# Rotary half-swap by transfers instead of matmuls, aggregated statistics, and a new order of work on every engine

### What is the reference?

```python
x = x + ln(attn(ln(x)))        # random-feature attention, rotary on q and k, 16 heads of 8
x = x + ln(ffn(ln(x)))         # time mixing with the token before, gate, squared relu
x = x + ln(recurrence(ln(x)))  # 32 states, h = lam * h + bu along the sequence
x = x + ln(moe(ln(x)))         # router, 8 experts (top 2), one shared expert

def rot(t):                                   # rotary: pairs of channels
    t1, t2 = ts[..., 0::2], ts[..., 1::2]
    re = t1 * cos - t2 * sin
    im = t1 * sin + t2 * cos
def _layernorm(x, eps=1e-05):
    return (x - mean(x)) / sqrt(var(x) + eps)
```

### Which lines change?

The swapped projections are dropped. ScalarE copies the plain product from PSUM to SBUF, two transfers per product exchange odd and even partitions, and VectorE multiplies and adds from SBUF. The small operations of the statistics become bn_aggr. The normalisations ahead of mixing, recurrence and router, which `normalise` did on VectorE, are done by `normalise_act` on ScalarE. Most of the loads are issued from ScalarE's queue. Every engine has a new order: fill and drain are written out call by call and no longer follow rounds, and the steady round is rearranged (ScalarE's silu table warm-up moves from ahead of chunk 0 to behind chunk 12). The diff, cut to its core:

```diff
-            dve.wait_ge(seen, 4 * b + 1)
-            s = stats[:, par, :, :]
-            dve.tensor_tensor(m[:, par, :, 2], s[:, :, 1], s[:, :, 4], ALU.subtract).then_inc(seen, 1)
...
+            dve.wait_ge(seen, b + 1)
+            for i in range(TPB):
+                ins = dve.bn_aggr(m[:, par, i, :], stats[:, par, i, :])
+            ins.then_inc(done, 1)
...
         def a_products_pe(pe, b, n):
-            m = 2 - 2 * n
-            plain, swapped = a_banks(b)[1 + n]
+            m = 1 - n
+            k = a_banks(b)[1 + n]
...
-            pe.matmul(banks[swapped][:, :], wqkv_sb[:, (m + 1) * D:(m + 2) * D], xta[:, :],
-                      start=True, stop=True).then_inc(a_qs, 1)
...
         def a_cat_dve(dve, b, n):
...
-            dve.tensor_tensor(rot[:, 1, :], banks[swapped][:, :], cst[:, C_SIN + pos:C_SIN + pos + TB],
+            dve.wait_ge(a_swap[n], 2 * 16 * (b + 1))
+            dve.tensor_tensor(swapped[:, n, :], swapped[:, n, :], cst[:, C_SIN + pos:C_SIN + pos + TB],
                               ALU.mult).then_inc(a_rot, 1)
...
+        def a_raw_act(act, b, n):
+            act.wait_ge(a_q, 2 * b + n + 1)
...
+            act.activation(linear(b, n), banks[a_banks(b)[1 + n]][:, :], ACT.Copy).then_inc(a_raw, 1)
+
+        def a_swap_sp(sp, b, n):
+            sp.wait_ge(a_raw, 2 * b + n + 1)
+            after(sp, a_catr, 2 * b + n - 1)
+            sp.dma_start(swapped[0:P:2, n, :], linear(b, n)[1:P:2, :]).then_inc(a_swap[n], 16)
+            sp.dma_start(swapped[1:P:2, n, :], linear(b, n)[0:P:2, :]).then_inc(a_swap[n], 16)
...
-            for i in range(-LF, 0):
-                fill(i)
-            for i in range(0, NB - LQ):
-                steady(i)
-            for i in range(NB - LQ, NB + 1):
-                drain(i)
+            fill()
+            for i in range(12):
+                steady(i)
+            drain()
```

More of the change, by code:

```diff
@@ L139, in bank_pe @@
         def bank_pe(pe, k):
-            if k in emptied:
-                after(pe, emptied[k][0], emptied[k][1])
+            for s, n in emptied.get(k, ()):
+                after(pe, s, n)
         def blocks(n):
@@ L263, in build @@
         q_lin, q_sq = sb("q_lin", [P, 2, TB]), sb("q_sq", [P, 2, TB])
-        rot = sb("rot", [P, 2, TB])
+        rot = sb("rot", [P, TB])
+        swapped = sb("swapped", [P, 2, TB])
+        a_raw = sem("a_raw")
+        a_swap = [sem("a_swap_k"), sem("a_swap_q")]
         vals = sb("vals", [P, TPB, D])
@@ L273, in build @@
         den = dx
+        used_dx = []
         ot_sb = sb("ot_sb", [P, TB])
@@ L463, in a_divide_dve @@
             dve.wait_ge(a_od, NG * (b + 1))
-            after(dve, b_xk, blocks(b - LQ + LB + 1))
+            for s, n in used_dx:
+                after(dve, s, n)
+            used_dx[:] = [(a_on, b + 1)]
             dve.reciprocal(den[:, :], banks[0][:, :]).then_inc(a_den, 1)
@@ L571, in b_mix_dve @@
             after(dve, b_xk, b)
-            after(dve, a_on, blocks(b - LB + LQ))
+            for s, n in used_dx:
+                after(dve, s, n)
+            used_dx[:] = [(b_xk, b + 1)]
             dve.tensor_tensor(dx[:, :], xs[:, par, 1:TB + 1], xs[:, par, 0:TB], ALU.subtract).then_inc(b_dx, 1)
@@ L972, in x_ystats_dve, with together, load_x @@
             stats(dve, nx, b, lambda i: yx[:, i * P:(i + 1) * P], X.ybn, X.ymv)
-        def together(eng, fill, steady, drain):
-            for i in range(-LF, 0):
-                fill(i)
-            for i in range(0, NB - LQ):
+        def together(fill, steady, drain):
+            fill()
+            for i in range(12):
                 steady(i)
-            for i in range(NB - LQ, NB + 1):
-                drain(i)
+            drain()
+        def load_x(eng, b0, b1, done):
+            eng.dma_start(xres[:, b0 * TB:b1 * TB].rearrange("p (c t d) -> p (c t) d", c=b1 - b0, t=TPB),
+                          x[b0:b1].rearrange("c (t p) d -> p (c t) d", p=P)).then_inc(done, 16)
         block = ctx.enter_context(nc.Block())
@@ L998, in _, with load_up, store @@
             sp.dma_start(scl_sb[:, :], scl).then_inc(l_attn, 16)
[L999 to L1012, removed]
+            load_x(sp, 1, 2, l_x[1])
+            def load_up():
+                sp.wait_ge(s_wsplit, 2)
+                sp.dma_start(wstage[:, :], wu).then_inc(l_up, 16)
+            def store(b):
                 sp.wait_ge(X.xa, b + 1)
@@ L1015, in _, with fill, steady, drain @@
                              blk(xres, b).rearrange("p (t d) -> p t d", t=TPB)).then_inc(s_out, 16)
+            def fill():
+                a_swap_sp(sp, 0, 0)
+                a_swap_sp(sp, 0, 1)
+                a_swap_sp(sp, 1, 0)
+                a_swap_sp(sp, 1, 1)
+                a_swap_sp(sp, 2, 0)
+                a_swap_sp(sp, 2, 1)
+                load_up()
+                a_swap_sp(sp, 3, 0)
+                a_swap_sp(sp, 3, 1)
+                a_swap_sp(sp, 4, 0)
+                a_swap_sp(sp, 4, 1)
+                a_swap_sp(sp, 5, 0)
+                a_swap_sp(sp, 5, 1)
+            def steady(i):
+                if has(i + 6):
+                    a_swap_sp(sp, i + 6, 0)
+                if has(i - 2):
+                    store(i - 2)
+                if has(i + 6):
+                    a_swap_sp(sp, i + 6, 1)
+            def drain():
+                store(10)
+                store(11)
+                store(12)
+                store(13)
+                store(14)
+                store(15)
+            together(fill, steady, drain)
             sp.wait_ge(s_out, 16 * NB)
@@ L1152, in _ @@
+            together(fill, steady, drain)
         @block.scalar
         def _(act):
+            act.wait_ge(l_consts, 32)
+            act.dma_start(wout_sb[:, :], wout).then_inc(l_attn, 16)
+            load_x(act, 2, NB, l_x[2])
+            for dst, src in ((wr_sb, wr), (wk_sb, wk), (wv_sb, wv), (mu_sb, mu)):
+                act.dma_start(dst[:, :], src).then_inc(l_mix, 16)
+            for dst, src in ((wlb_sb, wlb), (bl_sb, bl), (wc_sb, wc), (dp_sb, dp), (gate_sb, gate)):
+                act.dma_start(dst[:, :], src).then_inc(l_rec, 16)
@@ L1326, in _, with fill @@
-            together(act, fill, steady, drain)
+            def fill():
+                normalise_act(act, A, na, 0, xna)
+                a_xt_act(act, 0)
+                a_raw_act(act, 0, 0)
+                a_values_act(act, 0)
+                normalise_act(act, A, na, 1, xna)
+                a_xt_act(act, 1)
+                a_squares_k_act(act, 0)
+                a_raw_act(act, 0, 1)
+                a_keys_act(act, 0)
+                a_raw_act(act, 1, 0)
+                a_squares_q_act(act, 0)
+                normalise_act(act, A, na, 2, xna)
+                a_raw_act(act, 1, 1)
+                a_squares_k_act(act, 1)
+                split_hi_act(act, 0)
+                a_values_act(act, 1)
+                a_keys_act(act, 1)
+                a_xt_act(act, 2)
+                a_query_act(act, 0)
+                a_squares_q_act(act, 1)
+                a_raw_act(act, 2, 0)
+                a_raw_act(act, 2, 1)
+                a_y_act(act, 0)
+                a_squares_k_act(act, 2)
+                a_values_act(act, 2)
+                apply(act, A, nya, 0, ya, tmpa)
+                a_keys_act(act, 2)
+                normalise_act(act, A, na, 3, xna)
+                a_squares_q_act(act, 2)
+                normalise_act(act, Bp, nb, 0, xnb)
+                a_query_act(act, 1)
+                b_shift_act(act, 0)
+                a_xt_act(act, 3)
+                normalise_act(act, A, na, 4, xna)
+                a_raw_act(act, 3, 0)
+                a_raw_act(act, 3, 1)
+                a_values_act(act, 3)
+                a_y_act(act, 1)
+                b_key_act(act, 0)
+                b_gate_act(act, 0)
+                a_squares_k_act(act, 3)
+                apply(act, A, nya, 1, ya, tmpa)
+                a_keys_act(act, 3)
+                apply(act, Bp, nyb, 0, yb, tmpb)
+                a_xt_act(act, 4)
+                a_query_act(act, 2)
+                normalise_act(act, Bp, nb, 1, xnb)
+                normalise_act(act, C, ncx, 0, xnc)
+                b_shift_act(act, 1)
+                a_raw_act(act, 4, 0)
+                split_hi_act(act, 1)
+                a_squares_q_act(act, 3)
+                normalise_act(act, A, na, 5, xna)
+                c_front_act(act, 0)
+                c_gates_act(act, 0)
+                a_y_act(act, 2)
+                b_key_act(act, 1)
+                b_gate_act(act, 1)
+                a_raw_act(act, 4, 1)
+                a_values_act(act, 4)
+                apply(act, Bp, nyb, 1, yb, tmpb)
+                a_squares_k_act(act, 4)
+                apply(act, C, nyc, 0, yc, tmpc)
+                apply(act, A, nya, 2, ya, tmpa)
+                a_keys_act(act, 4)
+                a_xt_act(act, 5)
+                a_query_act(act, 3)
+                normalise_act(act, Bp, nb, 2, xnb)
```

(156 more changed lines are left out.)

1453 lines of the change are left out of this document (752 added, 701 removed).

### Where does the old version spend its time?

One profiled execution on the slowest core, in us unless ns is written; L12 is line 12 of the kernel. 1 busy time (PEld: TensorE's weight loads), 2 busy tenths in 40 slices (PEclk: granted clock), 3 DMA queues, 4 the chain that ended last, 5 costly groups with the idle time before them and its releaser, 6 DMA issues.

```text
span 1013.4 us, 20273 instructions
## 1 busy us (share of the span) xinstructions
PE 894.4 (88%) x7236; PEld 696.7 (69%) x7236; DVE 759.8 (75%) x2303; ACT 509.9 (50%) x1018; POOL 537.1 (53%) x777
## 2 busy tenths in 40 slices
PE   4764756799999999999999999999999898898995
PEld 2433444487777878787878777787878577687885
DVE  3456766788898989898888989898887869374442
ACT  2444433545555656556464655565554545344332
POOL 1123360447383838375664748383737475566444
PEclk9988857699999999999999999999999999999998
DMA  8201000000000000000000000000000000000000
GB/s 238 76 1 37 1 1 1 2 1 2 1 2 12 1 12 1 12 1 12 1 12 1 3 11 2 11 1 12 2 12 1 11 2 11 1 11 1 11 11 21
DMA packets 15572, 14.28 MB, mean 14 GB/s; under 512 B 1392, under 2 KB 13168, under 8 KB 15344
## 3 DMA queue, kind: packets, MB, share of 16 engines
q1 hardware_dynamic: 15472, 12.99, 4.4%
HBM read 8.80 MB, written 4.19 MB: 13 GB/s over the span
## 4 chain that ended last, share of the span: by engine, by line
PE 59%; DVE 13%; POOL 11%; issue 8%; ACT 8%; DMA 1%; POOLq 0%; SPq 0%; ACTq 0%; DVEq 0%
PE bank L912 10%; PE bank L889 4%; POOL wstage L952 3%; PE bank L894 3%; PE bank L896 3%; PE bank L895 3%; PE bank L891 3%; PE bank L890 3%; PE bank L236 3%; PE bank L314 3%; PE bank L318 3%; ACT kphi L497 2%; DVE gu L940 2%; PE bank L384 2%; PE bank L703 2%
## 5 line engine op out<-in xcount | busy, mean ns | idle before, releaser
L952 POOL TENSOR_TENSOR wstage<-gu,cw 128x512 f32<-128x512 f32 x176 | 224.9, 1282 | 228.7 <-DVE gu L940 228.4
L912 PEld LDWEIGHTS bank<-wd_sb,wstage 128*128 128x128 f32 (+1 forms) x1792 | 228.2, 192 | 36.3 <-POOL wstage L952 21.1
L912 PE MATMUL bank<-wd_sb,wstage 128*128 128x128 f32 (+1 forms) x1792 | 239.2, 278 | 7.4 <-POOL wstage L952 7.2
L925 ACT ACTIVATE sil<-bank 128x512 f32<-128x512 f32 (+1 forms) x224 | 132.3, 592 | 194.3 <-PE bank L891 191.6
L940 DVE TENSOR_TENSOR gu<-bank,sil 128x512 f32<-128x512 f32 x176 | 121.2, 689 | 111.2 <-PE bank L896 73.3
L889 PE MATMUL bank<-xh,wg_lo 128*128 128x512 f32 (+1 forms) x224 | 118.5, 529 | 0.0
L894 PE MATMUL bank<-xh,wu_lo 128*128 128x512 f32 (+1 forms) x224 | 89.1, 398 | 8.7 <-ACT sil L925 8.7
L895 PE MATMUL bank<-xl,wu_hi 128*128 128x512 f32 (+1 forms) x224 | 88.8, 397 | 0.0
L896 PE MATMUL bank<-xh,wu_hi 128*128 128x512 f32 (+1 forms) x224 | 88.7, 396 | 0.0
L891 PE MATMUL bank<-xh,wg_hi 128*128 128x512 f32 (+1 forms) x224 | 88.6, 396 | 0.0
L890 PE MATMUL bank<-xl,wg_hi 128*128 128x512 f32 (+1 forms) x224 | 88.6, 395 | 0.0
(11 more groups left out here) (220 smaller groups left out, 1982.0 us busy)
## 6 DMA issues: line engine op xcount, KB each, us to landing
out<-xres SPq DMA_DIRECT2D x16, 256.0 KB, 2.3
cst<-consts SPq DMA_DIRECT2D x1, 1024.0 KB, 7.8
wstage<-wg SPq DMA_DIRECT2D x1, 880.0 KB, 5.1
wstage<-wu SPq DMA_DIRECT2D x1, 880.0 KB, 4.4
wd_sb<-wd SPq DMA_DIRECT2D x1, 832.0 KB, 7.2
xres<-x SPq DMA_DIRECT2D x2, 256.0 KB, 4.4
wqkv_sb<-wqkv SPq DMA_DIRECT2D x1, 320.0 KB, 5.2
cst<-consts SPq DMA_DIRECT2D x1, 102.0 KB, 2.7
```

Source lines behind the costliest of these rows:

```text
L912: ins = pe.matmul(banks[4][:, i * P:(i + 1) * P], src[:, i * P:(i + 1) * P], wd_sb[0:m, j, :], start=(k == 0 and i == 0), stop=True, skip_ ...
L925: act.activation(sil[0:m, k % 2, :], banks[gate_bank(k)][0:m, :], ACT.Silu).then_inc(x_sil, 1)
L952: pool.tensor_tensor(gc[:, k % 3, :], gu[:, j % 2, :], cw[:, par, :], ALU.mult).then_inc(x_gc, 1)
```

### How fast was the old version?

| | before |
|---|---|
| median of 3 runs | 1018.77 us (1015.07 to 1019.63) |
| the profiled execution | 1015.23 us |
| its span | 1013.4 us |
| TensorE busy | 894.4 us (88%) |
| VectorE busy | 759.8 us (75%) |
| ScalarE busy | 509.9 us (50%) |
| GpSimd busy | 537.1 us (53%) |

### What happened to the run time?

New time over old: 0.9201, so faster.

The kernel takes 936.04 us (median of 4 runs, 933.35 to 938.16) against 1016.98 us before in the same comparison: a ratio of 0.9201 with a 95% interval of 0.9162 to 0.924. The profiled execution has a span of 936.4 us against 1013.4 us.

A forecast was written before the change was run, and what follows sets the result against it. It took TensorE to bound the steady stretch and chain latency the fill and, more weakly, the drain. Projections 18, VectorE slack 7, fill 40 and drain 8 sum to 73 us, so 946 us, range 912 to 985 us.

The forecast's parts named there:

- TensorE is the limit in the steady rounds: Steady stretch: TensorE sets the pace, busy 195.54 of 200 us, against VectorE 174.55 and ScalarE 114.27.
- 20 projections of 0.91 us would give 18 us there: Steady stretch: ten blocks' two swapped projections each, removed from TensorE, save 20 x 0.91 = 18 us.
- a slacker VectorE would recover 7 us of TensorE's idle time: Over 600 us: a slacker VectorE recovers half of TensorE's 4.5 idle us per 200, some 7 us.
- the fill would return 40 us: Fill: half of 62 idle us over five 40-us rounds, plus about 9 us from a higher clock: 40 us.
- the drain would return 8 us: Drain: idle 6 of 40 us over four blocks, returning perhaps 8 us.
- VectorE would give up work and ScalarE take it without overtaking TensorE: Normalisations move to ScalarE at 5.8 us plus two copies; ScalarE near 70%, VectorE about the same, neither overtaking TensorE.
- The 8.4 us a block for the three normalisations: VectorE gives up three normalisations per block, 12 x 0.696 = 8.4 us.
- The statistics, which the prediction counted at nothing on TensorE's path: Small statistics operations become fewer; nothing was counted for them on TensorE's path.
- The danger that it named: Copy, transfer, rotation lengthen the key-feature chain: TensorE held about 4 us in twelve steady rounds, fill gains nothing; about 1045 us; slower 0.08.
- The sum, 73 us: Whole kernel: 18 + 7 + 40 + 8 = 73 us saved, giving 946 us.
- the fill term: Fill: 40 us returned, as blocks slide past one another instead of marching in rounds and the clock rises.
- the terms for the steady rounds and the drain: Steady rounds: 18 us from projections and 7 us from VectorE's slack; drain: 8 us.

### Why was the prediction right, and which of its steps were not?

The main cause of the gain is the new order of the queues. With all the new operations and the old orders the kernel took 1078.95 us, 65 us more than the kernel before (1014.33 us); the changed kernel, which differs from it only in the orders, took 936.04 us. With the swapped projections' time put back on TensorE and the three normalisations put back on VectorE, the new orders still ran in 961.59 us against 1015.96 us, 54 us faster. The lighter work takes the new orders on from 961.6 to 936.0 us. The orders were not run with nothing else of the change: transfers and aggregated statistics were in every kernel with the new orders, so their own price there was not measured, and the 54 us are theirs and the orders' together. The statistics are no small part of VectorE's work: with projections and normalisations put back it was still busy only 422.8 us in the ten steady rounds, against 480.4 us before. In the old orders the same shorter statistics brought no gain. How much of the 65 us is due to the places given to the transfers in the old rounds is not separated either.

- That TensorE is the limit in the steady rounds, and that 20 projections of 0.91 us would give 18 us there: right for the new orders. Computing every projection twice in the changed kernel cost 16.3 us in the ten rounds and 19.2 us in all (the 0.91 us is a row of the fill; on the chain of a steady round a projection takes 0.86 us). It would not have held alone: dropping the swapped projections from the kernel before, with the exchange of pairs left out, gave 9.9 us in all (1014.33 to 1004.46 us) and 5.5 us in the ten rounds, as TensorE then waited 0.9 us a round for ScalarE's copy of the router's logits, a wait that had not been there.
- That a slacker VectorE would recover 7 us of TensorE's idle time: the term was mis-sized, and the new orders, which it did not price in the steady rounds, were the larger part. With about the same matmuls, ten rounds took 550.8 us before and 531.2 us with the projections doubled in the new orders, 19.6 us less; of that, idle time is 12.2 us and 7.4 us is busy time that became shorter (538.49 to 531.06 us). The prediction read 195.5 busy of 200 us as a ceiling of 2% on what waits could give. The busy time itself shrank for about the same matmuls, so the busy share had hidden over a third of what came back: the first gate matmul of a chunk is recorded with 0.529 us in the mean before and 0.486 us in the changed kernel. On top of that, rounds 10 and 11, which take in no new block, lost 12.6 us. The Trainium skill, Perfetto Trace Analysis, section Identifying the Most-Contended Engine, says that matmul busy share is no good measure of how close a kernel is to its limit; the trace agrees, with the 538.5 and 531.1 us for about the same work. The page's reason, that pipelined instructions look smaller in the trace, is not what these figures show: the order with the waits has the larger busy time. VectorE's slack itself, taken away in the new orders, cost 14.0 us, or 6.3 us with the projections doubled.
- That the fill would return 40 us, half of 62 idle us and some 9 us of clock: this step failed. It returned 11.8 us (195.1 to 183.3 us), and TensorE's idle time in it went only from 77.8 to 74.7 us. The stretch from the first transpose to the first expert chunk became 28.9 us shorter, but it started 17.1 us later, since the change had put the loads in ScalarE's queue ahead of the first normalisation, and the issue of one of them takes 13.6 us. The prediction gave the moved loads no time, though the same issue takes 13.50 us on SyncE's queue before. With the loads back on SyncE's queue the kernel took 928.93 us, 7.1 us less, and not 17, as the first swap then waits behind the loads until 33.5 us; the fill then returned 19.0 us (195.1 to 176.1 us). What it returns with the loads in the way of neither was not run. Besides the loads, the key features waited 11.9 us in the fill of the changed kernel for the squares of the rotated keys; all their waits in the fill before came to 7.2 us. The granted clock in the fill rose from 0.81 to 0.86; what that gave is not separated.
- That the drain would return 8 us: it returned 16.7 us in the last four blocks (167.6 to 150.9 us); the term was half of what came. This too is the new orders': with all the new operations and the old orders the same stretch took 168.4 us, and with projections and normalisations put back in the new orders 151.6 us.
- That VectorE would give up work and ScalarE take it without overtaking TensorE: right in the outcome: in the ten rounds VectorE fell to 384 of 515 us and ScalarE rose to 368. The 8.4 us a block for the three normalisations took the costliest one's 0.696 us a tile for all; the other two took 0.455 and 0.341 us, and the three were busy 83.7 us over the 16 blocks, 5.2 us a block. The statistics, which the prediction counted at nothing on TensorE's path, took more off VectorE: 170.3 us of small operations became 48.8 us.
- The danger that it named, a longer chain of copy, transfer and rotation held up by in-order queues, came out in size, but not shown to be by that chain: in the old orders with the new operations, 1078.95 us, TensorE was idle 3.4 us in each of the ten rounds, but its listed waits there were for ScalarE and GpSimd, and none for the rotation. In the fill of the changed kernel the longer chain does show, in the 11.9 us that the key features waited for the squares of the rotated keys; in seven of its steady rounds no matmul is listed as waiting.

The sum, 73 us, came close to the 77 us of span (81 us between the medians) by luck, because the fill term was too large by 28 us (40 - 11.8) and the terms for the steady rounds and the drain too small by 32 (48.5 - 25 for the twelve rounds, 16.7 - 8 for the drain).

### What carries over to other kernels?

Where several in-order queues feed one full engine, first look for waits that return once in every round, and move the consumer away from its producer, as was done here with five microseconds of other work between the key and the query features. With the projections' time put back, the new orders and the lighter VectorE were still worth 19.6 us in ten rounds; the work taken off TensorE was worth 16.3 us. An operation that is removed may pay in full only if the queues around it move up as well: here 1.1 of 1.6 us a round were lost in the old order, most of them as a wait at the next place where two engines meet. And a load moved to another engine's queue takes its issue time with it.

### What did the runs show of the hardware that was not expected?

The issue of a 64 KB load right behind the large load of x held its queue for 13.50 us (SyncE, before), 13.60 us (ScalarE, changed) and 13.36 us (SyncE, loads moved back), and between 12.5 and 14.3 us in all eight kernels, while most of the issues after it took 0.4 to 0.6 us. What it waited for was not tried. The Trainium skill, DMA: Bandwidth & Descriptors, section Issuing engines are not separate DMA queues, says that issuing from several engines saves only the sequencer's time, usually small beside the transfer; here the issue took 13.6 of the 16.2 us from issue to landing, and with the loads on a computing engine's queue the first matmul started 17.1 us later.

Each of the two transfers that swap odd and even partitions, 128 KB, landed in 2.0 to 2.1 us in the median, and in up to 6.0 us with the loads ahead of it on SyncE's queue. VectorE's multiplication of the swapped products took 0.684 us out of SBUF and 0.684 us out of PSUM before, and that of the plain products 0.678 us (queries) and 0.961 us (keys) out of SBUF, against 0.685 us out of PSUM before; so the copy to SBUF gave it no speed.
